# Evacuating one half of the second MLP layer's output on VectorE instead of ScalarE

## The edit

ScalarE evacuates only fc2_0. VectorE evacuates fc2_1 with two instructions of 128x256, with the same scale and shift. In a step of the loop this stands in VectorE's order right behind the last row maximum of the next pair, ahead of the loads of the next step's modulation. In the tail it stands behind the rounding of the last pair's MLP input, and for the last pair behind the load of its modulation.

```diff
+            def fc2_out(kind, n):
+
+                src, done = kind.full(dve, "fc2_1")
+                dve.wait_ge(m3b_ready, n + 1)
+                dve.wait_ge(gelu_split, J * (n + 1))
+                for b in range(2):
+                    t = slice(b * N, (b + 1) * N)
+                    last = v.tensor_scalar(gl[:, 1, t], src[:, t], m3b[:, b, 1, 0:1], m3b[:, b, 1, 1:2], ALU.mult, ALU.add)
+                last.then_inc(done, 1)
+
             def switch0(l):
...
                 if front:
                     maxima(kind, t + 1, t)
+                    if back:
+                        fc2_out(kind, t - 1)
                 else:
                     o_out(kind, t)
...
                 round_h3(kind, t)
+                fc2_out(LST, t - 1)
                 for i in range(2):
                     add_x(kind, f"xb{i}", t - 1, i)
                 load_m3b(t)
+                fc2_out(kind, t)
                 for i in range(2):
                     add_x(FINAL, f"xb{i}", t, i)
...
             def fc2_out(kind, n):
                 act.wait_ge(m3b_ready, n + 1)
                 act.wait_ge(gelu_split, J * (n + 1))
-                for c in range(C):
-                    modulate(kind, f"fc2_{c}", c, gl, m3b, 0, 1)
+                modulate(kind, "fc2_0", 0, gl, m3b, 0, 1)
```

## The computation

```python
mod = silu(c) @ w_ada + b_ada
shift_msa, scale_msa, gate_msa, shift_mlp, scale_mlp, gate_mlp = split(mod, 6, axis=1)
h = ln(x) * (1.0 + scale_msa) + shift_msa
q, k, v = split_heads(h @ w_qkv)                     # 16 heads of 16
attn = softmax(q @ k.T * scale)
o = (attn @ v) @ w_proj + b_proj
x = x + gate_msa * o
h2 = ln(x) * (1.0 + scale_mlp) + shift_mlp
m = gelu(h2 @ w_fc1 + b_fc1) @ w_fc2 + b_fc2         # 256 -> 1024 -> 256
x = x + gate_mlp * m
```

## Baseline

| What | Value |
|---|---|
| median of 3 executions | 2040.98 us (2035.13 to 2041.66) |
| profiled execution, its own time | 2034.79 us |
| its span in the profile | 2033.0 us |
| TensorE matmul busy | 1853.0 us (91%) |
| VectorE busy | 1379.6 us (68%) |
| ScalarE busy | 1040.6 us (51%) |
| GpSimd busy | 829.4 us (41%) |
| share of the chain that ended last: TensorE / VectorE / ScalarE | 55% / 13% / 4% |

### One profiled run, no edit

One profiled execution on the slowest core, in us unless ns is written; L12 is line 12 of the kernel. 1 busy time (PEld: TensorE's weight loads), 2 busy tenths in 40 slices (PEclk: granted clock), 3 DMA queues, 4 the chain that ended last, 5 costly groups with the idle time before them and its releaser, 6 DMA issues.

```text
span 2033.0 us, 39683 instructions
## 1 busy us (share of the span) xinstructions
PE 1853.0 (91%) x13176; PEld 1359.0 (67%) x13176; DVE 1379.6 (68%) x2522; ACT 1040.6 (51%) x1591; POOL 829.4 (41%) x700
## 2 busy tenths in 40 slices
PE   7888998478999999999999999998999999999988
PEld 6777776255666666666666666666666666666655
DVE  5888886567677666766776667766777667666722
ACT  3556553034445655555545644564556555655464
POOL 2566663312334343433544333433344334333423
PEclk7899898677999999999999999999999999999999
DMA  4200100753255424552455325541564245522600
GB/s 144 78 29 28 56 18 2 128 62 44 29 62 63 54 29 45 64 79 32 83 65 63 40 28 60 63 53 30 64 110 54 30 47 63 64 31 33 96 32 21
DMA packets 100794, 110.62 MB, mean 54 GB/s; under 512 B 13528, under 2 KB 91624, under 8 KB 100456
## 3 DMA queue, kind: packets, MB, share of 16 engines
q1 hardware_dynamic: 100712, 109.55, 36.7%
HBM read 28.09 MB, written 4.24 MB: 16 GB/s over the span
## 4 chain that ended last, share of the span: by engine, by line
PE 55%; DVE 13%; issue 7%; ACT 4%; DMA 1%; SPq 1%; DVEq 1%; POOL 1%; ACTq 0%; POOLq 0%
PE t_lin L1101 7%; PE t_avb L1195 6%; PE t_lin L1105 6%; PE t_lin L1102 6%; DVE t_mx L1504 6%; PE t_scb L1157 5%; PE t_lin L1242 5%; PE t_scb L1184 4%; PE t_lin L1243 3%; PE t_lin L1248 3%; ACT t_prob L1721 2%; PE t_lin L1121 2%; DVE t_h L1472 2%; PE t_lin L1205 1%; PE t_lin L97 1%
## 5 line engine op out<-in xcount | busy, mean ns | idle before, releaser
L1504 DVE TENSOR_REDUCE t_mx<-t_scb 128x4 f32<-128x1024 f32 x384 | 450.8, 1215 | 117.9 <-PE t_scb L1157 117.9
L1721 ACT ACTIVATE t_prob<-t_scb 128x1024 f32<-128x1024 f32 x384 | 377.6, 1036 | 261.3 <-PE t_scb L1184 260.8
L1773 POOL TENSOR_TENSOR t_g_lo<-t_gl,t_g_hi 128x512 fp32r<-128x512 f32 x192 | 247.1, 1287 | 439.2 <-ACT t_gl L1693 436.7
L1692 ACT ACTIVATE t_g_hi<-t_lin,t_bias 128x512 fp32r<-128x512 f32 x192 | 132.0, 687 | 452.0 <-PE t_lin L1105 450.4
L1773 POOL TENSOR_TENSOR t_h_lo<-t_h,t_h_hi 128x512 fp32r<-128x512 f32 x144 | 189.3, 1333 | 376.8 <-DVE t_h_hi L1458 223.2
L1101 PE MATMUL t_lin<-t_h_hi,t_w_hi 128*128 128x512 f32 x576 | 245.4, 426 | 6.5 <-ACT t_gl L1693 3.7
L1102 PE MATMUL t_lin<-t_h_hi,t_w_lo 128*128 128x512 f32 x576 | 228.6, 397 | 0.0
L1195 PE MATMUL t_avb<-t_prob,t_vaug 128*32 128x256 f32 x3072 | 207.3, 388 | 1.1 <-ACT t_oe L1725 1.1
L1242 PE MATMUL t_lin<-t_g_hi,t_w_hi 128*128 128x512 f32 x384 | 170.9, 445 | 23.2 <-DVE t_h L1472 23.2
L1157 PE MATMUL t_scb<-t_kp,t_qp 49*128 49x256 f32 x1536 | 158.9, 319 | 36.3 <-DVE t_mx L1504 22.9
L1157 PEld LDWEIGHTS t_scb<-t_kp,t_qp 49*128 49x128 f32 x1536 | 110.3, 194 | 113.9 <-issue 57.0
(11 more groups left out here) (198 smaller groups left out, 3570.5 us busy)
## 6 DMA issues: line engine op xcount, KB each, us to landing
t_qp<-t_qk_hi SPq DMA_DIRECT2D x192, 128.0 KB
t_kp<-t_qk_hi SPq DMA_DIRECT2D x192, 128.0 KB
t_qp<-t_qk_lo SPq DMA_DIRECT2D x96, 128.0 KB
t_kp<-t_qk_lo SPq DMA_DIRECT2D x96, 128.0 KB
g_adj<-in_adj SPq DMA_DIRECT2D x8, 880.0 KB, 4.6
t_prob<-in_tw SPq DMA_DIRECT2D x21, 256.0 KB, 3.8
xres<-in_x SPq DMA_DIRECT2D x8, 512.0 KB, 5.1
out_x<-xres SPq DMA_DIRECT2D x8, 512.0 KB, 3.1
```

Source lines behind the costliest of these rows:

```text
L1504: v.tensor_reduce(mx[:, b, :, p], scb[u % SC][:].rearrange("p s (i k) -> p s i k", i=BT), AX_X, ALU.max).then_inc(mx_free, 1)
L1721: a.activation(prob[:, r:r + SIDES], scb[u % SC][:], ACT.Exp).then_inc(exped, 1)
L1773: g.tensor_tensor(lo, src, hi.bitcast(F32), ALU.subtract).then_inc(done, 1)
```

## Forecast, written ahead of the run

The prediction took TensorE to bound the kernel at step boundaries, stopping there once for ScalarE. It added 7 to 8.6 us from the steps and about 1 us at the end to 8 to 9 us, giving 2032.5 us, range 2025 to 2039.

## On the chip

The kernel needs nearly the same time, 0.34% less.

The changed kernel took 2032.55 us (median of 6 executions, 2030.51 to 2036.81) against 2040.89 us for the kernel before (6 executions), a ratio of 0.9966 with a 95% interval of 0.9951 to 0.9982. A second, longer comparison stands among the experiments and came out smaller: 0.9993, 0.9972 to 1.0014.

What follows compares the result with a forecast made beforehand.

Steps and rivals of the forecast that it cites:

- a gain of over 0.3%: Whole kernel: the case that the change makes it faster by over 0.3%, chance 0.60.
- within 0.3%: Whole kernel: the case that its time stays within 0.3% of the kernel before, chance 0.35.
- The size per step: At the boundary of two steps, TensorE gains nearly its whole wait: 0.35 to 0.43 us in some 20 steps.
- The end: At the very end, about 1 us goes of the 2.3 us that the final transposes waited for ScalarE.
- Nothing later in a step hangs on a clock of its own, so the gain should stay: Rest of each step: nothing there takes back the 7 to 8.6 us TensorE gains at the step boundaries.
- The forecast's way to a slower kernel: VectorE, held at the new wait, delays ln1_0's evacuation or modulation loads 0.5 us a step: 11 us, about 2052 us; chance 0.05.

## Afterwards

### Why the prediction was right, and where it was not

The main cause of the gain inside a step is the one forecast: PSUM bank 1, which holds the second half of the MLP's output, comes free sooner. Before, ScalarE emptied the two banks of that output one after the other, and TensorE stood 0.40 us ahead of the second half of the next projection. With VectorE beside it the wait is gone (8.6 us in 20 steps became 0.2 us in one). A step is the work on one pair of sequences; of the 21 steps between the first and the tail, the fifteen that neither hold a weight switch nor stand right behind one are 0.42 us shorter on average, 6.4 us together. With two extra instructions that keep ScalarE as busy as before, while VectorE still empties bank 1, such a step took 65.46 us, as in the changed kernel and not the 65.88 us of the kernel before. So it isn't ScalarE's lighter load.

The time forecast, 2032.5 us, is what the first comparison measured, 2032.55 us. Much of that agreement is luck. The forecast gave 0.60 to a gain of over 0.3%, and the first comparison lies there with 0.34%; a longer comparison of the same two kernels gave 0.07%, which lies in the case "within 0.3%", given 0.35. The range, 2025 to 2039 us, also holds the medians of the kernel before in two later comparisons (2035.07 and 2035.30 us). Term by term:

- The size per step, 0.35 to 0.43 us, was right. The waits went in nearly all of some 20 steps, as forecast, but only fifteen steps came out shorter.
- The end, forecast at 1 us, gave 0.8 us: the last transposes wait 1.5 us instead of 2.3 us.
- The step that failed was "Nothing later in a step hangs on a clock of its own, so the gain should stay". It looked at one boundary, where VectorE's wait for the MLP's last matmul costs nothing. At the two layer switches VectorE's next work is the split of the next layer's first weights, and TensorE waits for that. The new evacuation, with 1.85 us of waiting ahead of it, stands in front, and TensorE's wait grew from 2.2 to 4.8 us and from 5.1 to 7.2 us. The two steps became 2.2 and 1.7 us longer. Behind the two switches of the MLP's weights the evacuation and the splits stand ahead of the evacuation of the next pair's first transposes (ln1_0); TensorE's wait for that grew from 0.4 to 1.7 and 1.8 us, and the two steps became 0.9 us longer each. So 5.7 us of the 6.4 us were taken back. With the evacuation moved behind the first weights' splits, the two longer waits were 2.2 and 5.2 us and their steps 67.8 and 70.9 us instead of 70.4 and 72.8 us, so the evacuation's place made them. The forecast's way to a slower kernel had the right engine, VectorE held at the new wait, but put the delay at ln1_0 or the modulation loads in every step: ln1_0 was delayed at a cost in two steps only, and the greater loss was at the first weights' splits.

The Trainium skill, "PSUM — Partial Sum Buffer", section "Engine vs sequencer instructions", says that VectorE's queue is strictly first in, first out. The trace agrees: the first split started at 869.34 us, behind the evacuation at 868.43 us, though in the kernel before the same split waited for nothing but the issue of the instruction (0.24 us).

By these step lengths, leaving aside the steps that ran partly at half clock right behind the two layer switches, the sum is a gain of 6.4 + 0.8 - 5.7 = 1.5 us, about 0.07%, where the forecast added up 8 to 9 us (its terms reach 9.6 us). The longer comparison measured as much, 2033.73 us (12 executions) against 2035.30 us (17), 0.9993 (0.9972 to 1.0014), but its interval also allows no gain. And what was left aside may undo the sum: the step behind the first layer switch was 2.1 and 2.5 us longer in two traces of the changed kernel than in the kernel before, and it was longer in every trace in which VectorE evacuates in the loop. So a net gain of the change is not shown.

The first comparison, 0.9966 (0.9951 to 0.9982), set the changed kernel's 2032.55 us against 2040.89 us for the kernel before, and of the two it is mainly the kernel before that moved: its median was 5.6 to 5.8 us lower in two later comparisons of 29 and 17 executions, while the changed kernel's moved by 1.2 us. One source of such movement lies in what the change doesn't touch: in six traces the graph layer, ahead of anything changed, let the first step start between 474.2 and 481.5 us. So of the first comparison's 8.3 us at most about 1.5 us can be traced to the change, as a gain of 7.2 us and a loss of 5.7 us, with the half-clock stretch still to be taken off. How much of the rest is chance stays open, since both intervals would allow a gain of 0.2 to 0.3%.

### What to carry to other kernels

When work moves to an engine that is idle at the place you look at, list every other place where the same line of its program runs: loops, the ends of loops, switches and tails. An evacuation that waits for another engine delays all that stands behind it in order, so ask at each place what stands behind it, and which of the two is waited for first. Moved behind the first weights' splits, this one cost less there (70.4 us became 67.8 us); behind the late splits it was itself waited for, 1.7 us, and the step was no shorter. And read a change of some tenths of a per cent from the lengths of its steps, since totals can move by more than that on their own.

### What the runs showed of the hardware

TensorE's granted clock falls to half for short stretches, and they do not come at the same places in every execution. The step after the first layer switch ran at 0.96 and 0.97 after waits of 4.8 and 4.7 us in two traces of the changed kernel, and at 1.00 after 2.2 us in the kernel before; but with the evacuation behind the splits it ran at 0.97 after only 2.2 us. So the length of that wait alone does not decide it. The step after the second switch took 66.60 us in one trace of the changed kernel and 68.02 us in the other.

The three kernels in which VectorE evacuates in the loop had lower mean clocks than those without: 0.9521 (12 executions) for the changed kernel in the longer comparison, 0.9508 (12) with ScalarE kept busy and 0.9532 (12) with the evacuation behind the splits, against 0.9553 (17) and 0.9548 (29) for the kernel before and 0.9552 (12) with the tail alone changed. At the same 0.956 the kernel before took 2034.1 to 2035.3 us (four executions) and the changed one 2027.9 and 2029.2 us. So some of the gain may be lost again in clock; why the clock is lower was not settled.

The Trainium skill, "TensorE: Matmul & The Clock Gate", section "Part 1: The HAM clock gate", says that there are two clocks, 2.4 GHz and half of it, and that where the change falls varies from run to run of the same kernel. The traces agree with both: in the traces shown here matmuls of one kind stand 0.23 or 0.43 us apart, and the same step of the same kernel differed by 1.4 us.

The two engines take nearly the same time for the evacuation of 128x256 from PSUM: 561 ns on ScalarE, 536 ns on VectorE.
